# Pool rows of the quiet batches: from selection matmuls to a DRAM table and an adding indirect DMA

## The chip, the core and the metric

The kernel runs on one NeuronCore of a Trainium2 chip. Its five engines work side by side and meet through semaphores: TensorE (PE, matrix products into PSUM), VectorE (DVE), ScalarE (ACT), GpSimd (POOL) and SyncE (SP, which here only issues DMAs). Sixteen DMA engines move data between DRAM and SBUF, for all queues together. The metric is the time of one execution on the device in microseconds, as a median of runs.

## What is computed

The input x has 64 batches of 512 tokens with 512 numbers each; there is a context of 77 patches with 1024 numbers per batch. The first half (call it mix) normalizes each token, projects it, and adds a pool row that is chosen by the token's place in the batch:

```python
h = einsum('bld,ed->ble', rmsnorm(layernorm(x)) * g_res, W_in) + b_in
s = scan over the 77 patches of (rmsnorm(ctx) * g_init)[..., :512]   # decaying sum
plug = clip(cumsum(boundary_mask, axis=1) - 1, 0, 76)                # a patch for each token
x1 = x + tanh(g_xattn) * (h + s[plug])
```

All patch lengths are 4, so the boundaries are tokens 3, 7, ..., 307, and the tokens from 307 on all take patch 76. The second half (experts) routes each token of layernorm(x1) to 2 of 8 experts, whose lists hold 1024 tokens each, filled in order, and adds tanh(g_ffn) times the gated result of the expert to x1. Tokens that find a full list get nothing there.

## The kernel before

Function mix works through the batches in order, four tiles of 128 tokens to a batch; batches come in turns of four (GROUP), since x_in, c_in and x1 have four buffers each. Every product is taken as three, of high and low halves in the type fp32r. A tile goes through these steps: ScalarE normalizes it (norm_tile), TensorE turns it (turn_tile, L480), ScalarE copies the high half (hi_tile), VectorE takes the low half (lo_tile), TensorE projects it by 12 products (project, L503 to L505), and VectorE adds it to x with the gate as a factor, into x1 (add_tile, L756). TensorE turns tile n+1 before it projects tile n.

The pool rows of a batch are 77 rows of 512 and a bias row. They are made one batch ahead: VectorE scales the context (patches), ScalarE and GpSimd take the halves (hi_patch, lo_patch), three products give the rows in ps_d (depool, L489 to L491), ScalarE and VectorE split them again (hi_pool, lo_pool). VectorE makes a one-hot matrix of 77 patches by 512 tokens (onehots) from the plug numbers, which SyncE loads for each batch from DRAM (load_plug). Two products per tile, L522 and L523, then select and add the rows in the same PSUM tile as the projection:

```python
eng.matmul(ps_o[j][:], onehot[k % 2][:, own], pool_hi[k % 2][:], start=False, stop=False)
eng.matmul(ps_o[j][:], onehot[k % 2][:, own], pool_lo[k % 2][:], start=False, stop=True).then_inc(mixed, 1)
```

The first 16 batches are also routed while they pass (route_step, and enter on GpSimd, which scatters the tokens into the lists). VectorE then raises a flag. If no list is open, all engines but SyncE go to a branch without routing (all_full); the batches there are the quiet ones. The order on each engine is that of the code, and each engine waits in that order. For every batch SyncE waits for x1, stores it, and loads x, context and plug of the batch four later. Ahead of the last turn it loads the first expert weights.

GpSimd raises the variance to the power of minus one half for the batch two ahead (root, L403), once VectorE has gathered its statistics in the last tile of the batch at hand (spreads). Between mix and experts all engines meet at a barrier; then SyncE loads the first tokens of the lists (tok, L1047), which TensorE turns at once (L1126). GpSimd later gathers the rows of x1 that an expert adds to (acc, L1086).

## Time and profile before

| | us |
|---|---|
| median of 3 runs (2193.82 to 2197.72) | 2195.02 |
| the profiled execution | 2194.82 |
| its span, first to last instruction | 2193.0 |
| TensorE busy | 2153.1 |
| VectorE busy | 1175.6 |
| ScalarE busy | 834.7 |
| GpSimd busy | 419.6 |

The span is the trace's own time; the execution lasts a little longer at its ends. Mix takes it up to 1098 us, the experts the rest. A product on TensorE is shown longer than it holds the engine, since products overlap: the distance from one start to the next tells the price. The SP queue's rows show how long the issue of a transfer took, not the transfer.

### The profile page before, as it was taken

The page shows a single profiled execution, that of the slowest core. Times are in us where ns is not written, and L with a number is a line of the kernel's source. Part 1 is how long each engine was busy: PE and PEld are TensorE (multiplying, and loading weights), DVE is VectorE, ACT ScalarE, POOL GpSimd, SP SyncE. Part 2 cuts the span into 40 slices and gives each one's busy share as a digit, 9 for nine tenths or more (in the row PEclk, how much of TensorE's full clock was granted, in tenths as well). Part 3 has the DMA queues.
Part 4 walks back from the last instruction along what each step waited for, and adds up shares of the span by engine and source line. Part 5 has one row for each costly group of instructions (what it writes and reads, how often), then busy time and mean ns, then how long its engine had stood idle before and what let it go on. Part 6 is the DMA issues. An engine that isn't in the chain of part 4 may idle for free. (4 is left out here: it accounts for less than half of the span.)

```text
span 2193.0 us, 30597 instructions
## 1 busy us (share of the span) xinstructions
PE 2153.1 (98%) x10461; PEld 1781.6 (81%) x10461; DVE 1175.6 (54%) x2592; ACT 834.7 (38%) x1353; POOL 419.6 (19%) x391
## 2 busy tenths in 40 slices
PE   5999999999999999999989999999999999999998
PEld 4888888888888888888868888888888888888887
DVE  7788787666666766666544243333424334243331
ACT  3565665444444544444333132231313213132230
POOL 2155555111111111111100201102011020210202
PEclk8999999999999999999999999999999999999999
DMA  4466643454545445454351332214222242332301
GB/s 141 137 221 211 230 149 115 165 169 151 181 146 175 156 164 170 149 182 147 114 174 58 130 97 92 91 60 140 77 96 86 72 129 77 99 107 62 121 24 58
DMA packets 161889, 280.90 MB, mean 128 GB/s; under 512 B 23439, under 2 KB 61647, under 8 KB 161775
## 3 DMA queue, kind: packets, MB, share of 16 engines
q1 hardware_dynamic: 140164, 227.09, 32.1%
q0 software_dynamic: 18560, 50.63, 6.6%
q10 hardware_dynamic: 3051, 1.73, 0.3%
q8 instruction: 64, 1.05, 0.2%
q14 instruction: 50, 0.41, 0.1%
HBM read 178.39 MB, written 111.64 MB: 132 GB/s over the span
## 5 line engine op out<-in xcount | busy, mean ns | idle before, releaser
L503 PE MATMUL ps_o<-w_hi,xt_hi 128*128 128x512 f32 x1024 | 424.4, 414 | 0.0
L505 PE MATMUL ps_o<-w_hi,xt_lo 128*128 128x512 f32 x1024 | 403.2, 394 | 0.0
L504 PE MATMUL ps_o<-w_lo,xt_hi 128*128 128x512 f32 x1024 | 400.1, 391 | 0.0
L620 ACT ACTIVATE xt_hi<-ps_t 128x512 fp32r<-128x512 f32 x256 | 152.8, 597 | 451.6 <-PE ps_t L480 451.6
L756 DVE SCALAR_TENSOR_TENSOR x<-ps_o,gate,x_in 128x512 f32<-128x512 f32 x256 | 191.9, 750 | 199.0 <-PE ps_o L523 199.0
L1283 DVE TENSOR_TENSOR prod<-ps_a,silu 128x512 f32<-128x512 f32 x128 | 88.5, 691 | 301.9 <-PE ps_a L1134 280.0
L1091 POOL DMA_INDIRECT out_x<-new,this_ids x64 | 68.3, 1067 | 873.2 <-DVE new L1294 873.2
L505 PEld LDWEIGHTS ps_o<-w_hi,xt_lo 128*128 128x128 f32 x1024 | 192.6, 188 | 44.3
L1225 ACT ACTIVATE h_hi<-prod 128x512 fp32r<-128x512 f32 x128 | 80.9, 632 | 371.0 <-DVE prod L1283 371.0
L504 PEld LDWEIGHTS ps_o<-w_lo,xt_hi 128*128 128x128 f32 x1024 | 194.3, 190 | 34.0
L503 PEld LDWEIGHTS ps_o<-w_hi,xt_hi 128*128 128x128 f32 x1024 | 193.3, 189 | 34.7
L749 DVE TENSOR_TENSOR xt_lo<-ps_t,xt_hi 128x512 fp32r<-128x512 f32 x256 | 176.8, 691 | 75.2 <-ACT xt_hi L620 71.5
L614 ACT ACTIVATE xn<-x_in,shift,scale 128x512 f32<-128x512 f32 x256 | 206.2, 806 | 1.6 <-DVE shift L729 1.6
L1132 PE MATMUL ps_y<-o_hi,h_hi 128*128 128x512 f32 x512 | 205.1, 401 | 0.0
L1132 PE MATMUL ps_g<-t_hi,wv_hi 128*128 128x512 f32 x512 | 200.5, 392 | 1.5 <-DVE t_lo L1245 1.5
L1134 PE MATMUL ps_y<-o_hi,h_lo 128*128 128x512 f32 x512 | 200.2, 391 | 0.0
L1133 PE MATMUL ps_g<-t_lo,wv_hi 128*128 128x512 f32 x512 | 200.2, 391 | 0.0
L1134 PE MATMUL ps_g<-t_hi,wv_lo 128*128 128x512 f32 x512 | 200.1, 391 | 0.0
L1133 PE MATMUL ps_y<-o_lo,h_hi 128*128 128x512 f32 x512 | 199.5, 390 | 0.0
L1132 PE MATMUL ps_a<-t_hi,wv_hi 128*128 128x512 f32 x512 | 199.5, 390 | 0.0
L1134 PE MATMUL ps_a<-t_hi,wv_lo 128*128 128x512 f32 x512 | 199.4, 389 | 0.0
L1133 PE MATMUL ps_a<-t_lo,wv_hi 128*128 128x512 f32 x512 | 199.3, 389 | 0.0
(132 smaller groups left out, 3452.5 us busy)
## 6 DMA issues: line engine op xcount, KB each, us to landing
x_in<-in_x SPq DMA_DIRECT2D x64, 1024.0 KB
out_x<-x SPq DMA_DIRECT2D x63, 1024.0 KB, 5.2
c_in<-in_ctx SPq DMA_DIRECT2D x64, 308.0 KB
tok<-tokens_dram SPq DMA_DIRECT2D x64, 256.0 KB, 2.8
o_raw<-in_W_out SPq DMA_DIRECT2D x64, 256.0 KB, 4.5
weights<-in_W SPq DMA_DIRECT2D x16, 512.0 KB, 3.7
weights<-in_V SPq DMA_DIRECT2D x16, 512.0 KB, 5.4
wv_raw<-in_W SPq DMA_DIRECT2D x16, 512.0 KB, 4.0
```

Source lines behind the costliest of these rows:

```text
L503: eng.matmul(ps_o[j][:], xt_hi[j][:, own], w_hi[:, c, :], start=c == 0, stop=False)
L504: eng.matmul(ps_o[j][:], xt_hi[j][:, own], w_lo[:, c, :], start=False, stop=False)
L505: eng.matmul(ps_o[j][:], xt_lo[j][:, own], w_hi[:, c, :], start=False, stop=False)
L614: eng.activation(xn[t % 2][:], x_in[k][:, t, :], ACT.Identity, bias=shift[k % 2][:, t:t + 1], scale=scale[k % 2][:, t:t + 1]).then_inc(nor ...
L620: eng.activation(xt_hi[j][:], ps_t[j][:], ACT.Copy).then_inc(hi_ready, 1)
L749: eng.tensor_tensor(xt_lo[j][:], ps_t[j][:], xt_hi[j][:].bitcast(F32), ALU.subtract).then_inc(lo_ready, 1)
L756: eng.scalar_tensor_tensor(x1[k][:, t, :], ps_o[t % 2][:], gate[:], x_in[k][:, t, :], ALU.mult, ALU.add).then_inc(x1_ready, 1)
L1132: eng.matmul(out, s_hi, m_hi, start=first, stop=False)
L1133: eng.matmul(out, s_hi, m_lo, start=False, stop=False)
L1134: return eng.matmul(out, s_lo, m_hi, start=False, stop=last)
L1225: eng.activation(h_hi[:, h, s * HALF:(s + 1) * HALF], prod[s][:], ACT.Copy).then_inc(h_hi_ready, 1)
L1283: eng.tensor_tensor(prod[s][:], ps_a[s][:], silu[s][:], ALU.mult).then_inc(prod_ready, 1)
```

## The change

In the quiet branch, from batch 17 on (FIRST_GATHERED), the two selection products of a tile are left out, and with them the split of the pool rows, the one-hot matrix and the load of the plug numbers. ScalarE writes the pool rows with the gate multiplied in (gate_pool) to SBUF, SyncE stores them to one of four tables in DRAM (store_gated), and GpSimd issues four indirect DMAs per batch (add_gathered): each fetches for 128 tokens the row of the table that the token's plug number names, and adds it to x1 in SBUF. SyncE waits for the four (added) before it stores x1; the load of the batch four later now stands ahead of that wait. The bias is part of every pool row. The plug numbers are turned once, by two products and one VectorE step, into row numbers with a token to a partition (plug_rows). SyncE reads the flag as well. Batch 16 still selects by products.

On TensorE, between the third and the fourth tile of the last but one batch, before:

```order
L505 MATMUL ps_o<-w_hi,xt_lo 128x512
L522 MATMUL ps_o<-pool_hi,onehot 128x512
L523 MATMUL ps_o<-pool_lo,onehot 128x512
L480 MATMUL ps_t<-eye,xn 128x128 [waits lo_ready,hi_ready,normed]
L480 MATMUL ps_t<-eye,xn 128x128 x3
L489 MATMUL ps_d<-patch_hi,decay_hi 78x512 [waits pool_hi_ready,pool_lo_ready,patch_lo_ready,patch_hi_ready]
L490 MATMUL ps_d<-patch_lo,decay_hi 78x512
L491 MATMUL ps_d<-patch_hi,decay_lo 78x512
```

and after (L553 is the transposes, L565 to L567 the pool products, L579 to L581 the projection):

```order
L580 MATMUL ps_o<-w_lo,xt_hi 128x512
L581 MATMUL ps_o<-w_hi,xt_lo 128x512
L553 MATMUL ps_t<-eye,xn 128x128 [waits lo_ready,hi_ready,normed]
L553 MATMUL ps_t<-eye,xn 128x128 x3
L565 MATMUL ps_d<-patch_hi,decay_hi 77x512 [waits gated_ready,patch_lo_ready,patch_hi_ready]
L566 MATMUL ps_d<-patch_lo,decay_hi 77x512
L567 MATMUL ps_d<-patch_hi,decay_lo 77x512
```

The pair L522, L523 is gone from in front of the transposes, and the pool products wait for gated_ready (ScalarE's copy of the rows before) where they waited for both halves.

On SyncE, from the last turns before (the loop's body has the same order, with the loads of x, context and plug after each store):

```order
L384 DMA out_x<-x_2 128x4x512 [waits x1_ready]
L379 DMA out_x<-x_3 128x3x512 [waits x1_ready]
L381 DMA out_x<-x_3 128x512 [waits x1_ready]
L343 UNCONDITIONAL_BRANCH
L1042 UNCONDITIONAL_BRANCH [waits barrier_Pool_Activation_PE_DVE_SP_release]
L1047 DMA tok<-tokens_dram 128x512 x4
```

and the same place after:

```order
L414 DMA pool_dram<-early 77x512 [waits gated_ready]
L427 DMA out_x<-x_2 128x4x512 [waits added2,x1_ready]
L427 DMA out_x<-x_3 128x3x512 [waits added3,x1_ready]
L427 DMA out_x<-x_3 128x512
L442 UNCONDITIONAL_BRANCH [waits plug_loaded3,plug_loaded2,plug_loaded1]
L1191 UNCONDITIONAL_BRANCH [waits barrier_Pool_Activation_PE_DVE_SP_release]
L1196 DMA tok<-tokens_dram 128x512 x4
```

The stores of the last batch wait for added3, and both its parts stand behind that wait; the barrier and the token loads stand behind them.

On SyncE, a quiet batch after, in the middle of the stage (pool_dram is the table, early the buffer of the gated rows):

```order
L427 DMA out_x<-x_1 128x4x512 [waits added1]
L414 DMA pool_dram<-early 77x512 [waits gated_ready]
L367 DMA x_in<-in_x 128x4x512 [waits x1_ready]
L368 DMA c_in<-in_ctx 77x1024
L427 DMA out_x<-x_2 128x4x512 [waits added2]
```

Before, a batch was the store, then the loads; the store now stands behind the loads and behind the gathers, and in front of the next table.

The diff, cut to what the steps need:

```diff
-        def turns(eng, turn, after, rest=None):
+        def turns(eng, turn, quiet_batch, after, rest=None):
 
 
             for g in range(ROUTED):
...
-                turn(LAST, False, True)
+                for b in range(GROUP * ROUTED, BATCH):
+                    quiet_batch(b, b % GROUP)
...
+                def store_halves(b, k, row_tiles):
+                    eng.wait_ge(x1_ready, TPB * (b + 1) - 1)
+                    eng.dma_start(row_tiles[:, 0:TPB - 1], x1[k][:, 0:TPB - 1]).then_inc(x1_stored[k], DMA)
+                    eng.wait_ge(x1_ready, TPB * (b + 1))
+                    eng.dma_start(row_tiles[:, TPB - 1:], x1[k][:, TPB - 1:]).then_inc(x1_stored[k], DMA)
...
-                turn(0)
-                with eng.Fori(1, LAST) as g:
+                def store_gated(b):
+
+                    eng.wait_ge(gated_ready, b - FIRST_GATHERED + 1)
+                    eng.dma_start(pool_dram[b % GROUP], gated_pool[b % 2]).then_inc(gated_stored[b % 2], DMA)
+
+                def gathered_batch(b, k):
+                    row_tiles = x1_dram[b].rearrange("(t p) d -> p t d", p=P)
+                    if b + 1 < BATCH:
+                        store_gated(b + 1)
+                    eng.wait_ge(x1_ready, TPB * (b + 1))
+                    if b + GROUP < BATCH:
+                        load(b + GROUP, k)
+                    if b >= FIRST_GATHERED:
+                        eng.wait_ge(added[k], added_of(b))
+                    halves_of_last = (slice(0, TPB - 1), slice(TPB - 1, TPB)) if b == BATCH - 1 else (slice(0, TPB),)
+                    for own in halves_of_last:
+                        eng.dma_start(row_tiles[:, own], x1[k][:, own]).then_inc(x1_stored[k], DMA)
+
...
+                for g in range(ROUTED):
                     turn(g)
-
-                eng.wait_ge(w_lo_ready, KC)
-                load_quarter(eng, io, shared.weights[:].rearrange("p (m c h) -> p m c h", m=2, c=KC), 0, 0, shared.first_loaded)
-                turn(LAST, last=True)
+                eng.wait_ge(flag_ready, FLAGS)
+                flag = eng.value_load(active[0:1, 0:1], min_val=0, max_val=1)
+                with eng.If(flag > 0):
+                    with eng.Fori(ROUTED, LAST) as g:
+                        turn(g)
+                    load_first_quarter()
+                    turn(LAST, last=True)
+                with eng.Else():
+                    for b in range(GROUP * ROUTED, BATCH):
+                        if b == GROUP * LAST:
+                            load_first_quarter()
+                        gathered_batch(b, b % GROUP)
+                    for i in range(1, GROUP):
+                        eng.wait_ge(plug_loaded[i], DMA * (ROUTED + 1))
...
+                def add_gathered(b, k):
+
+                    hold(eng, gated_stored[b % 2], stored_of(b), passed)
+                    for t in range(TPB):
+                        hold(eng, x1_ready, TPB * b + t + 1, passed)
+                        column = t // 2 * BATCH + b
+                        eng.indirect_dma_start(
+                            x1[k][:, t, :], None, pool_dram[k], bass.IndirectOffsetOnAxis(plug_rows[:, t % 2, column:column + 1], 0),
+                            bounds_check=PATCHES - 1, oob_is_err=True, compute_op=ALU.add).then_inc(added[k], DMA)
+
+                def quiet_batch(b, k):
+                    if b == FIRST_GATHERED:
+                        hold(eng, plug_rows_ready, 1, passed)
+                    if b + 1 < BATCH:
+                        lo_patch(b + 1, (k + 1) % GROUP)
+                    if b + 2 < BATCH:
+                        root(b + 2, (k + 2) % GROUP)
+                    if b >= FIRST_GATHERED:
+                        add_gathered(b, k)
...
-                def depool(b, k):
+                def depool(b, k, quiet=False):
 
...
-                    wait_count(eng, pool_hi_ready, b)
-                    wait_count(eng, pool_lo_ready, b)
...
+                    if isinstance(b, int) and b > FIRST_GATHERED and quiet:
+                        eng.wait_ge(gated_ready, b - FIRST_GATHERED)
+                    else:
+                        wait_count(eng, pool_hi_ready, b)
+                        wait_count(eng, pool_lo_ready, b)
...
+                def project(n, t, between, last=False):
...
-                        eng.matmul(ps_o[j][:], xt_lo[j][:, own], w_hi[:, c, :], start=False, stop=False)
+                        mm = eng.matmul(ps_o[j][:], xt_lo[j][:, own], w_hi[:, c, :], start=False, stop=last and c == KC - 1)
...
+                    if last:
+                        mm.then_inc(mixed, 1)
...
+                        for h in range(2):
+                            mm = eng.matmul(ps_turned[:, h * P:(h + 1) * P], plug[:, h * P:(h + 1) * P], eye16[:],
+                                            start=True, stop=True, skip_group_check=True)
+                        mm.then_inc(plug_turned, 1)
...
+                def quiet_batch(b, k):
+                    for t in range(TPB):
+                        n = TPB * b + t
+                        end = b == BATCH - 1
+                        if not (end and t == TPB - 1):
+                            turn_tile(n + 1, (t + 1) % 2)
+                        if t == TPB - 1 and not end:
+                            depool(b + 1, k + 1, quiet=True)
+                        if b < FIRST_GATHERED:
+                            mix_tile(n, b, k, t, lambda: None)
+                        else:
+                            project(n, t, lambda: None, last=True)
...
+                def gate_pool(row):
+
+                    eng.wait_ge(pooled, row + 1)
+                    if row >= FIRST_GATHERED + 2:
+                        eng.wait_ge(gated_stored[row % 2], stored_of(row - 2))
+                    eng.activation(gated_pool[row % 2], ps_d[0:PATCHES, :], ACT.Copy, scale=gate[0:PATCHES, :]).then_inc(gated_ready, 1)
...
+                        if t == TPB - 1 and not end:
+                            if b + 1 < FIRST_GATHERED:
+                                hi_pool(b + 1, nk)
+                            else:
+                                gate_pool(b + 1)
...
                                 if not end:
                                     lo_pool(b + 1, nk)
+                            if isinstance(n, int) and n == TPB - 1:
+                                eng.wait_ge(plug_turned, 1)
+                                eng.tensor_scalar(plug_rows[:], ps_turned[:, 0:2 * P].rearrange("p (h j) -> p h j", h=2), 1.0, 1.0,
+                                                  ALU.max, ALU.subtract).then_inc(plug_rows_ready, 1)
                             add_tile(n, g, k, t)
...
+                def quiet_batch(b, k):
+                    nk, ak = (k + 1) % GROUP, (k + 2) % GROUP
+                    end = b == BATCH - 1
+                    for t in range(TPB):
+                        n = TPB * b + t
+                        if not (end and t == TPB - 1):
+                            lo_tile(n + 1, (t + 1) % 2)
+                        if b + 2 < BATCH:
+                            stats(b + 2, (b + 2) // GROUP + 1, ak, (t,))
+                        if t == 0 and not end:
+                            shifts(b + 1, nk)
+                            patches(b + 1, nk)
+                            if b + 1 < FIRST_GATHERED:
+                                onehots(b + 1, (b + 1) // GROUP + 1, nk)
+                        if t == TPB - 1:
+                            if b + 2 < BATCH:
+                                spreads(b + 2, ak)
+                            if b + 1 < FIRST_GATHERED:
+                                lo_pool(b + 1, nk)
+                        add_tile(n, b // GROUP, k, t)
```

## Rows read from the trace of the kernel before

**Rows 1.** The page, parts 1 and 2: busy us and share of each engine; the granted clock.

```profile
PE 2153.1 (98%) x10461; PEld 1781.6 (81%) x10461; DVE 1175.6 (54%) x2592; ACT 834.7 (38%) x1353; POOL 419.6 (19%) x391
...
PEclk8999999999999999999999999999999999999999
```

**Rows 2.** The entries into the token lists: count, ns, first and last start.

```profile
L418 POOL DMA_INDIRECT tokens_dram<-rows,slot x104: 972/973/1292, 114.5 to 372.3; - x104
```

**Rows 3.** TensorE in order of time, a quiet tile: start, us, operation.

```profile
700.27 0.40 PE L522 MATMUL ps_o<-pool_hi,onehot 78*128 78x512 f32 x1
700.51 0.39 PE L523 MATMUL ps_o<-pool_lo,onehot 78*128 78x512 f32 x1
700.74 0.60 PE L480 MATMUL ps_t<-eye,xn 128*128 128x128 f32 x4
...
703.94 0.40 PE L522 MATMUL ps_o<-pool_hi,onehot 78*128 78x512 f32 x1
704.17 0.39 PE L523 MATMUL ps_o<-pool_lo,onehot 78*128 78x512 f32 x1
704.41 0.60 PE L480 MATMUL ps_t<-eye,xn 128*128 128x128 f32 x4
```

**Rows 4.** Groups by line, shapes apart: busy us, mean ns, idle before.

```profile
L522 PE MATMUL ps_o<-pool_hi,onehot 78*128 78x512 f32 x256 | 101.4, 396 | 0.0
```

**Rows 5.** SyncE's queue in order of time, two batches' stores: start, us of issue.

```profile
701.86 0.42 SPq L384 DMA_DIRECT2D out_x<-x  x1
702.47 0.40 SPq L348 DMA_DIRECT2D x_in<-in_x  x1
...
717.20 0.42 SPq L384 DMA_DIRECT2D out_x<-x  x1
```

**Rows 6.** VectorE in order of time, a batch's first tile.

```profile
702.00 0.69 DVE L749 TENSOR_TENSOR xt_lo<-ps_t,xt_hi 128x512 fp32r<-128x512 f32 x1 [0.32 <-ACT xt_hi L620]
...
703.94 0.48 DVE L741 TENSOR_SCALAR onehot<-p_in,rank 77x512 fp32r<-77x512 f16 x1
704.67 0.75 DVE L756 SCALAR_TENSOR_TENSOR x<-ps_o,gate,x_in 128x512 f32<-128x512 f32 x1 [0.26 <-PE ps_o L523]
```

**Rows 7.** GpSimd in order of time, one quiet batch.

```profile
704.77 1.29 POOL L407 TENSOR_TENSOR patch_lo<-patch,patch_hi 78x512 fp32r<-78x512 f32 x1 [3.78 <-ACT patch_hi L608]
715.16 1.17 POOL L403 TENSOR_TENSOR scale<-spread,half 128x5 f32<-128x5 f32 x1 [9.10 <-DVE spread L724]
```

**Rows 8.** GpSimd in order of time, the scatters of a routed batch.

```profile
343.77 0.98 POOL L418 DMA_INDIRECT tokens_dram<-rows,slot  x1 [0.30 <-issue]
345.06 0.97 POOL L418 DMA_INDIRECT tokens_dram<-rows,slot  x1 [0.30 <-issue]
```

**Rows 9.** DMA, 701 to 717 us in 40 slices: busy tenths, GB/s; queue 1.

```profile
DMA  0000499999989999999978653000000000100000
GB/s 0 0 0 0 184 369 384 343 374 261 210 179 215 292 394 374 374 410 410 399 297 297 197 159 108 0 0 0 0 0 0 0 0 0 41 0 0 0 0 0
...
q1 hardware_dynamic: 1232, 2.49, 46.9%
```

**Rows 10.** DMA queues of the page: packets, MB, share of 16 engines.

```profile
q0 software_dynamic: 18560, 50.63, 6.6%
```

**Rows 11.** TensorE in order of time, from one stage to the next.

```profile
1098.24 0.40 PE L523 MATMUL ps_o<-pool_lo,onehot 78*128 78x512 f32 x1
1103.35 1.85 PE L1126 MATMUL e_ps_t<-eye,tok 128*128 128x128 f32 x8 [4.71 <-DMA tok<-tokens_dram]
```

**Rows 12.** SyncE's queue in order of time, the same place.

```profile
1096.22 0.37 SPq L379 DMA_DIRECT2D out_x<-x  x1
1099.45 0.35 SPq L381 DMA_DIRECT2D out_x<-x  x1
1100.36 7.79 SPq L1047 DMA_DIRECT2D tok<-tokens_dram  x8
```

**Rows 13.** The experts' plain gathers, 1500 to 1700 us: issue to landing.

```profile
DMA to landing us min/median/max: 3.4/3.5/6.7
```

More of the change, by code:

```diff
@@ L133, in mix @@
         pos = sb("pos", [P, SEQ // 2], F16)
-        is_end = [sb(f"is_end{i}", [P, SEQ // 2], F16) for i in range(MARKS)]
+        early = sb("early", [P, MARKS * SEQ // 4])
+        is_end = [early[:, i * SEQ // 4:(i + 1) * SEQ // 4].bitcast(F16) for i in range(MARKS)]
         eye16 = sb("eye16", [P, P], F16)
@@ L259, in mix @@
         onehot_ready = sem("onehot_ready")
+        plug_turned = sem("plug_turned")
+        plug_rows_ready = sem("plug_rows_ready")
+        gated_ready = sem("gated_ready")
+        gated_stored = [sem(f"gated_stored{i}") for i in range(2)]
+        added = [sem(f"added{i}") for i in range(GROUP)]
         passed = sem("passed_mix")
@@ L285, in mix @@
         plug_dram = nc.dram_tensor("plug_dram", [BATCH, SEQ], F16, kind="Internal").ap()
+        pool_dram = [nc.dram_tensor(f"pool_dram{i}", [PATCHES, D], F32, kind="Internal").ap() for i in range(GROUP)]
         LOADS = [
@@ L298, in mix @@
         ROUTED = 4
+        FIRST_GATHERED = GROUP * ROUTED + 1
+        FLAGS = 1
         ENTRIES = TOP_K * TPB * DMA
@@ L329, in all_full @@
             def all_full():
-                for g in range(ROUTED, LAST):
-                    turn(g, False, False)
-                turn(LAST, False, True)
+                for b in range(GROUP * ROUTED, BATCH):
+                    quiet_batch(b, b % GROUP)
             flagged(still_open, all_full)
@@ L467, in fill_lists @@
                     eng.wait_ge(blanked, DMA * EXPERTS * ET)
-                turns(eng, turn, after, fill_lists)
+                turns(eng, turn, quiet_batch, after, fill_lists)
                 eng.drain()
@@ L540, in route_step @@
                         wait_count(eng, r_copied, TPB * r + q)
+                        if isinstance(r, int) and r == 0 and q == 0:
+                            eng.wait_ge(plug_rows_ready, 1)
                         for c in range(KC):
@@ L556, in add_marks @@
                     eng.wait_ge(marked, p + 1)
-                    eng.matmul(ps_m[:, 0:SEQ // 2], eye16[:], is_end[i][:], start=first, stop=last,
+                    eng.matmul(ps_m[:, 0:SEQ // 2], eye16[:], is_end[i], start=first, stop=last,
                                skip_group_check=True).then_inc(mark_added, 1)
@@ L591, in after @@
                         route_step(b, k, t)
-                turns(eng, turn, after)
+                turns(eng, turn, quiet_batch, after)
             @block.scalar
@@ L690, in after @@
                         route_step(b // GROUP, b, k, t)
-                turns(eng, turn, after)
+                turns(eng, turn, quiet_batch, after)
             @block.vector
@@ L942, in turn, with quiet_batch @@
                         hold(eng, flag_ready, g - ROUTED + 2, passed)
+                def quiet_batch(b, k):
+                    nk, ak = (k + 1) % GROUP, (k + 2) % GROUP
+                    end = b == BATCH - 1
+                    for t in range(TPB):
+                        n = TPB * b + t
+                        if not (end and t == TPB - 1):
+                            lo_tile(n + 1, (t + 1) % 2)
+                        if b + 2 < BATCH:
+                            stats(b + 2, (b + 2) // GROUP + 1, ak, (t,))
+                        if t == 0 and not end:
+                            shifts(b + 1, nk)
[8 more added lines that the diff above has]
+                        add_tile(n, b // GROUP, k, t)
                 def after(b, k):
@@ L955, in free_slots @@
                                              ALU.mult, ALU.add).then_inc(free_ready, 1)
-                turns(eng, turn, after, free_slots)
+                turns(eng, turn, quiet_batch, after, free_slots)
 def experts(nc, io, x1_dram, tokens_dram, shared):
```

58 lines of the change are left out of this document (36 added, 22 removed).

## The prediction

> **What bounds the kernel now.** I read the busy line and the clock line of the page first [rows 1]: TensorE is busy for 2153.1 us of 2193.0, at a granted clock of 9 tenths or more in every slice but the first. The reader is to see that no other engine comes near it, VectorE, the next, having 54%. The profiled execution took 2194.82 us, its span 2193.0 and 1.8 around it. It stands 0.2 us under the median of 2195.02, so I make the sum against 2194.8 and correct nothing.
>
> Next, whether the changed branch runs at all. The entries into the token lists are 104, eight to a batch, and the last starts at 372.3 us [rows 2]: after 13 batches the lists are full, the flag closes routing after batch 15, and batches 16 to 63 are quiet. The new form holds from batch 17 on: 47 batches, 188 tiles.
>
> Then one quiet tile in order of time [rows 3]. The two selection products start at 700.27 and 700.51, the four transposes at 700.74; the next pair starts at 703.94 and 704.17, its transposes at 704.41. A product lasts 0.39 us by its own row, but the next starts 0.23 after it, so spacing, not duration, is the price. The tile takes 704.41 - 700.74 = 3.67 us, the pair 0.47 of it. There is no idle time before any of these rows: a product taken out comes straight off the time, as long as nothing else becomes late. The 256 first products of the pair have one mean, 396 ns, so the tile stands for all [rows 4]. The store of one batch is issued 15.34 us after that of the batch before [rows 5], which is the batch's period.
>
> **Part 1: the selection products go.** 188 tiles x 0.47 = 88 us (87.4 to 89.3, as the starts are read to 0.01 us). A batch then wants 15.34 - 4 x 0.47 = 13.46 us of TensorE. The three products that make the pool rows stay, 77 columns wide in place of 78, which changes nothing.
>
> What is late next? On VectorE the low half of the next tile starts at 702.00 and lasts 0.69 [rows 6]; the projection that reads it comes after the transposes at 704.41, now 703.94. That leaves over a microsecond. In the first tile of a batch the one-hot row (703.94, 0.48 us) and in the last the split of the pool rows leave this engine. They were under the cover of TensorE, so they pay nothing themselves; they only make the cover thicker. ScalarE copies the pool rows out with the gate as a scale, where it copied them without: the same instruction, nothing.
>
> **Part 2: four adding gathers per batch on GpSimd.** In its row the root for batch b+2 stands ahead of the gathers of batch b, and it starts when the last tile is nearly done (715.16, for 1.17) [rows 7]. So all four go out in a heap at the batch's end. The trace has no adding DMA. The nearest rows are the plain scatters, 0.98 us each with 0.30 between them [rows 8]: 4 x 1.28 = 5.1 us. Queued behind them is the low half of the patch rows of batch b+2, 1.29 us long [rows 7], for which TensorE waits three tiles into the batch. Before, a batch starts on TensorE at 700.74 + 15.34 = 716.08 and the root ends at 716.33. With the last tile 0.47 shorter that is 0.7 into the batch; 0.7 + 5.1 + 1.29 = 7.1 us. The pool products come at 3 x 3.20 + 0.35 = 9.95. So 2.8 us are spare, 0.7 for each gather: at up to 1.68 us apiece nothing is lost. I take no cost; the upper end is twice the row, 1.96, which with its gap overruns by 4 x 0.28 = 1.1 us a batch, 53 us in all.
>
> **Part 3: the traffic.** In the 16 us around one batch's transfers queue 1 moves 2.49 MB and holds 46.9% of the sixteen engines, 7.50 us or 3.01 us per MB; its best slices carry 410 GB/s, 2.44 us per MB [rows 9]. The change drops the one-hot source (0.08 MB) and adds the table's store (0.16): 2.57 MB, 6.3 to 7.7 us. The gathers bring 1.05 MB. A plain gather costs 2.86 us per MB (6.6% of 2193.0 us for 50.63 MB) [rows 10], 3.0 us a batch; that is the lower end, 8.9 to 10.9 in all. An add must fetch the old row, fetch the table's row and write the sum. If a second fetch counts as one more pass, the batch wants 11.4 to 14.05 us; if the write counts apart too, 13.9 to 17.2. TensorE wants 13.46. I take two passes, since in a plain transfer fetch and write are already one price, and a value inside its 11.4 to 14.05, because the slices at 410 GB/s are those in which loads and a store run together, as they will all the time. So TensorE stays the bound, but by little; this is the weakest step.
>
> The Trainium skill, DMA: Bandwidth & Descriptors, Rules for kernel authors, says that an accumulating DMA reads its destination and writes it later; by that the second fetch is real, and its sum would be the two passes, 11.4 to 14.05. No run here shows it yet.
>
> All these transfers have a cover. The load of batch b+4 is issued when batch b is added, as now, [rows 5] and is first used two batches on, at least 13.5 us later. On SyncE a new wait stands: for the gathers, with the store of x1, the table store of b+2 and then the next load behind it. The buffer of x1 is wanted again only after three batches, the table after one. Nobody waits while the gathers land within about 13 us.
>
> Most tokens past 307 of a batch read the same table row, 205 of 512. The nearest row is the one-hot source, one line read by 77 partitions at the end of the burst [rows 9]: there the rate falls 197, 159, 108, but the busy digits fall with it (6, 5, 3), so an engine keeps its rate. I add nothing.
>
> **Part 4: the end of the stage.** Here the cover is gone. TensorE ends at 1098.24 and starts the experts at 1103.35, when the first tokens have landed [rows 11]. SyncE stores the last tile at 1099.45 and asks for tokens at 1100.36, after the engines have met [rows 12]. Now the last tile's gather must land first: an indirect gather lands 3.4 to 6.7 us after issue, median 3.5 [rows 13]. Then two stores are issued, not one: 0.6. The token loads stand in the same queue behind 1.05 MB and not 0.26: 0.79 x 2.44 = 1.9 us. Together 6.0 us, bounds 4.0 (the stores hidden) and 9.7 (6.7 + 0.6 + 0.79 x 3.01). At the start, two small products and one VectorE step turn the row numbers, once: 0.5 us, by two spacings of 0.23.
>
> **Sum.** 2194.8 - 88 + 6.0 + 0.5 = 2113.3 us.
>
> **The rivals.** First, another resource becomes the bound, between the two periods. For it speaks that two passes at the mean price make 14.05 us: 47 x (14.05 - 13.46) = 28 us back, 2141. GpSimd at 1.96 us per gather gives 2113 + 53 = 2166. Against it, the full-rate slices and the 2.8 us spare. It fills 2121 to 2190.
>
> Second, slower than before: the adding gather is far dearer than a copy, since each row is fetched, added and written in turn with little overlap. Its place is the sixteen DMA engines in the quiet stretch. It decides once a batch's transfers last over 15.34 us, that is once the 1.05 MB take 15.34 - 7.7 = 7.6 us (2.5 plain gathers) at the mean price, or 15.34 - 6.3 = 9.0 (3.0) at full rate. At four passes the batch is 16.5 to 20.4 us, 1.2 to 5.1 over the present period, and the time 2194.8 + 47 x 1.2 + 6.5 = 2258 to 2194.8 + 47 x 5.1 + 6.5 = 2441. The load that VectorE waits for is then what is late. For it: no row shows an adding DMA, and three passes end at 17.2. Against it: the plain gather next to it is as cheap as a load.
>
> Third, the branch isn't taken and nothing changes, 2195. The 104 entries speak against it.
>
> **How the numbers follow.** TensorE stays the bound, 2105 to 2121 by the bounds of part 4 and the pair: 0.60. Another bound between the periods: 0.20. Slower by the adding DMA: 0.17. No change: 0.03. The range leaves out the slower case and the very top of the second: 2105 to 2185. Faster by over 0.2% (4.4 us, about what a measurement of this kernel can tell from no change): 0.80; same 0.03; slower 0.17.
>
> **What would show it.** In the profile after, stores of x1 issued every 13.46 us in the quiet stretch with no idle time on TensorE show parts 1 to 3 right; The selection products of each kind should count 68, not 256. Idle TensorE before the pool products, put down to the low half of the patch, means GpSimd. Idle time behind VectorE, which itself waits for a load, means traffic, and the DMA share then stands near full. The gap before the experts' first transposes should grow from 4.7 to about 10.7 us. I am wrong if the period stays at 15 or above, or if an adding gather takes GpSimd over 1.68 us.

## The result

The changed kernel takes 2187.49 us (median of 20 runs, 2180.89 to 2194.45) against 2195.67 (20 runs of the kernel before): a ratio of 0.9963, 95% interval 0.9954 to 0.9973. It is faster by 0.37%. The forecast was 2113 us in a range of 2105 to 2185; the median lies 2.5 us above the range's top. The profiled execution took 2189.74 us with a span of 2187.9, so against the sum of 2113.3 some 76 us are missing.

The page after, parts 1 to 3, answers to [rows 1] and [rows 10].

```profile
PE 2089.7 (96%) x10087; PEld 1720.8 (79%) x10087; DVE 1125.6 (51%) x2497; ACT 837.0 (38%) x1353; POOL 726.3 (33%) x579
...
PEclk8999999999999999999989999999999999999999
DMA  4466643899999989999851422224222232332301
...
q0 software_dynamic: 45632, 99.92, 19.7%
```

TensorE works 63 us less, and no longer without a gap. GpSimd's queue moved 49.3 MB more (47 batches of 1.05 MB); its share of the engines' span rose from 6.6% to 19.7%.

TensorE in order of time, a quiet batch in which nothing is late, answers to [rows 3]:

```profile
693.43 0.60 PE L553 MATMUL ps_t<-eye,xn 128*128 128x128 f32 x4
...
706.90 0.60 PE L553 MATMUL ps_t<-eye,xn 128*128 128x128 f32 x4
```

From transposes to transposes the batch takes 13.47 us, where part 1 said 13.46. ScalarE's square of the context runs once a batch; its first and last row between 420 and 1020 us, of 40, give the real period:

```profile
421.29 1.05 ACT L701 ACTIVATE squares<-c_in 77x1024 f32<-77x1024 f32 x1
...
1015.66 1.06 ACT L701 ACTIVATE squares<-c_in 77x1024 f32<-77x1024 f32 x1 [2.61 <-DMA c_in<-in_ctx]
```

(1015.66 - 421.29) / 39 = 15.24 us: nearly the 15.34 of before. These 39 periods x (15.24 - 13.46) = 69 us; with 4.7 us more than forecast at the stage's end that is 74 of the missing 76. What was waited for, 400 to 1000 us (us in all, times, longest), and the stretch itself (busy us by engine, clock, DMA share, GB/s):

```profile
ACT squares L701 <- DMA c_in<-in_ctx: 72.8, 24, 5.3
DVE tile_stats L837 <- DMA c_in<-in_ctx: 72.2, 24, 5.3
...
PE ps_t L553 <- ACT xn L711: 41.5, 22, 4.0
```

```profile
SPq L427 <- DMA x<-pool_dram,plug_rows: 456.0, 39, 14.3
```

```profile
400.00:1000.00 600.00, 558.31 (x2666) 450.94 (x2665) 373.72 (x793) 292.54 (x475) 357.90 (x239) 0.97 0.94 238
```

TensorE waits for ScalarE, which is behind a load: x and context come too late, up to 5.3 us. No row has TensorE waiting for the low half of the patch rows or for the copy of the pool rows, ahead of its pool products.

Not all of TensorE's loss there is idle time. It is idle for 41.7 us of the 600; its 2666 products would take 536 us at the rate of the kernel e2 below (2983 in 600 us), and they took 558. So some 22 us, an estimate from these rows, are products that ran slower: the granted clock averages 0.97 there, and around a wait of 3.49 us that ends at 518.42 it stands at its lower level, 1.2 GHz (0.50 of the upper):

```profile
518.42 1.12 PE L553 MATMUL ps_t<-eye,xn 128*128 128x128 f32 x4 [3.49 <-ACT xn L711]
```

```profile
517.40:524.20 6.80, 5.78 (x16) 4.72 (x17) 3.23 (x5) 2.27 (x4) 1.13 (x1) 0.50 1.04 253
```

In e1, e2, e5, e10 and e12 below, where the long waits are gone, the clock is at 1.00 in this stretch and this part comes back too; no run separates the two.

Where the load stands, SyncE's queue shows; it answers to [rows 5]. The first gather of that batch, from GpSimd's order of time, and the statistics that read the load, from VectorE's, follow.

```profile
709.09 0.41 SPq L427 DMA_DIRECT2D out_x<-x  x1
709.54 0.45 SPq L414 DMA_DIRECT2D pool_dram<-early  x1
710.04 0.41 SPq L367 DMA_DIRECT2D x_in<-in_x  x1
710.50 1.76 SPq L368 DMA_DIRECT2D c_in<-in_ctx  x1
724.98 0.41 SPq L427 DMA_DIRECT2D out_x<-x  x1
```

```profile
707.83 1.61 POOL L513 DMA_INDIRECT x<-pool_dram,plug_rows  x1 [0.19 <-issue]
```

```profile
724.92 0.69 DVE L837 BATCH_NORM_STATS2 tile_stats<-x_in 128x6 f32<-128x512 f32 x1 [2.58 <-DMA c_in<-in_ctx]
```

SyncE waits some 12 us for the gathers (456.0 / 39) and then issues everything in one clump: store of x1, table store, load. The context issued at 710.50 is there at 724.92, 14.4 us later. The gathers that begin at 707.83 are all down at 724.98, 17.15 us later.

### The profile page after: what moved, and what is told of

Read it like the earlier page. It is cut to its first block and busy times, and to the rows that moved or that the text cites. A ratio compares the mean times of both kernels' runs of the same rounds, so it can differ in the third digit from the quotient of the medians.

```text
span 2187.9 us, 29704 instructions
## 1 busy us (share of the span) xinstructions
PE 2089.7 (96%) x10087; PEld 1720.8 (79%) x10087; DVE 1125.6 (51%) x2497; ACT 837.0 (38%) x1353; POOL 726.3 (33%) x579
## 3 DMA queue, kind: packets, MB, share of 16 engines
q0 software_dynamic: 45632, 99.92, 19.7%
## 5 line engine op out<-in xcount | busy, mean ns | idle before, releaser
L579 PE MATMUL ps_o<-w_hi,xt_hi 128*128 128x512 f32 x1024 | 430.4, 420 | 0.0
L581 PE MATMUL ps_o<-w_hi,xt_lo 128*128 128x512 f32 x1024 | 409.3, 400 | 0.0
L580 PE MATMUL ps_o<-w_lo,xt_hi 128*128 128x512 f32 x1024 | 407.4, 398 | 0.0
L513 POOL DMA_INDIRECT x<-pool_dram,plug_rows x188 | 304.3, 1619 | 58.2 <-issue 50.1
L581 PEld LDWEIGHTS ps_o<-w_hi,xt_lo 128*128 128x128 f32 x1024 | 196.6, 192 | 45.0
L579 PEld LDWEIGHTS ps_o<-w_hi,xt_hi 128*128 128x128 f32 x1024 | 197.4, 193 | 36.5
L837 DVE BATCH_NORM_STATS2 tile_stats<-x_in 128x6 f32<-128x512 f32 x256 | 174.7, 685 | 82.4 <-DMA c_in<-in_ctx 82.4
L456 POOL TENSOR_TENSOR scale<-spread,half 128x5 f32<-128x5 f32 x64 | 77.8, 1216 | 389.8 <-DVE spread L848 389.8
L553 PE MATMUL ps_t<-eye,xn 128*128 128x128 f32 x1024 | 158.2, 278 | 49.9 <-ACT xn L711 48.1
L553 PEld LDWEIGHTS ps_t<-eye,xn 128*128 128x128 f32 x1024 | 127.5, 143 | 92.2 <-ACT xn L711 60.1
```

What stands on the lines that cost most here:

```text
L513: eng.indirect_dma_start(x1[k][:, t, :], None, pool_dram[k], bass.IndirectOffsetOnAxis(plug_rows[:, t % 2, column:column + 1], 0), bounds_ ...
L553: mm = eng.transpose(ps_t[j][:, c * P:(c + 1) * P], xn[j][:, c * P:(c + 1) * P], eye[:])
L579: eng.matmul(ps_o[j][:], xt_hi[j][:, own], w_hi[:, c, :], start=c == 0, stop=False)
L580: eng.matmul(ps_o[j][:], xt_hi[j][:, own], w_lo[:, c, :], start=False, stop=False)
L581: mm = eng.matmul(ps_o[j][:], xt_lo[j][:, own], w_hi[:, c, :], start=False, stop=last and c == KC - 1)
L837: eng.bn_stats(tile_stats[k % 2][:, t, :], x_in[k][:, t, :]).then_inc(stats_done, 1)
```

## The experiments

All of them change only the quiet batches. "Period" is worked out as above from the first and last square of the context between 420 and 1020 us; "landing" is the mean time from the issue of the context's load to the start of the square that waited for it, over the squares that did wait.

| kernel | time, us | ratio to before (95%) | period | waited for the load | landing |
|---|---|---|---|---|---|
| changed kernel | 2187.49 | 0.9963 (0.9954-0.9973) | 15.24 | 26 of 40 | 14.4 |
| e1 gathers copy, no add | 2118.2 | 0.9647 (0.9627-0.9666) | 13.51 | 14 of 42 | 12.8 |
| e2 gathers' wait and store one batch late | 2120.84 | 0.9656 (0.9640-0.9672) | 13.48 | none | - |
| e3 a quarter of x loaded | 2134.55 | 0.9721 (0.9695-0.9748) | 13.85 | 14 of 42 | 11.4 |
| e5 gathers copy, VectorE adds | 2115.52 | 0.9631 (0.9615-0.9647) | 13.48 | none | - |
| e4 last batch without gathers | 2179.16 | 0.9916 (0.9895-0.9937) | 15.07 | 29 of 40 | 14.4 |
| e6 as e2, 0.52 MB more a batch | 2131.68 | 0.9702 (0.9685-0.9718) | 13.78 | 35 of 42 | 15.7 |
| e7 as e5, last stores from ScalarE | 2114.82 | 0.9631 (0.9615-0.9647) | 13.48 | none | - |
| e8 wait, store, load | 2155.88 | 0.9815 (0.9799-0.9832) | 14.50 | 32 of 42 | 13.4 |
| e10 wait, load, store | 2122.42 | 0.9668 (0.9652-0.9684) | 13.53 | 11 of 42 | 11.9 |
| e9 load from ScalarE | 2209.5 | 1.0069 (1.0047-1.0090) | 15.52 | 25 of 39 | 13.7 |
| e11 wait, load, store, table | 2240.15 | 1.0215 (1.0187-1.0242) | 16.28 | none | - |
| e12 wait, table, load, store | 2121.24 | 0.9660 (0.9644-0.9676) | 13.62 | 20 of 42 | 11.9 |

**First round: full engines (A) or order (B).** A says that the sixteen DMA engines are full, because an added row costs twice a copied one. B says that they have room and the load is late because it stands behind SyncE's wait for the gathers.

e1, the add taken out:

```diff
-  bounds_check=PATCHES - 1, oob_is_err=True, compute_op=ALU.add).then_inc(added[k], DMA)
+  bounds_check=PATCHES - 1, oob_is_err=True).then_inc(added[k], DMA)
```

> The gathers stay where they are but copy in place of adding; the output thus lacks the projected part of the quiet batches, nothing else is left out. Theory A (the sixteen DMA engines are full because an adding row takes them twice as long as a copied one): a batch's transfers fall from 14.1 to about 11.0 us, under TensorE's 13.47, the DMA share from 0.94 to about 0.80, and 47 batches go from 15.0 to 13.47 us: 2187 - 72 = 2115 us, 2108 to 2122. Theory B (the engines have room; the loads are late because they stand behind SyncE's wait for the gathers): the wait and the order stay, the gathers land somewhat sooner, 2140 to 2175 us.

e2, the same traffic in another order (`store_added(b)` holds the wait for the gathers of b and the store of its x1):

```diff
     if b + GROUP < BATCH:
         load(b + GROUP, k)
-    if b >= FIRST_GATHERED:
-        eng.wait_ge(added[k], added_of(b))
...
-        eng.dma_start(row_tiles[:, own], x1[k][:, own]).then_inc(x1_stored[k], DMA)
+    if b == GROUP * ROUTED:
+        eng.dma_start(row_tiles, x1[k][:]).then_inc(x1_stored[k], DMA)
+    elif b > FIRST_GATHERED:
+        store_added(b - 1)
```

> SyncE's wait for the gathers of a batch and its store go behind the load that follows one batch later; no load stands behind gathers that have just been issued. Traffic is the same. Theory A: the engines still need 14.1 us a batch, so at best 2187 - 47 x 0.9 = 2145 us, 2145 to 2190. Theory B: the loads are in time, TensorE's 13.47 us a batch come back: 2115 us, 2108 to 2122.

e3, less traffic in the old order, one tile of x loaded for four:

```diff
...
-                        load(b + GROUP, k)
+                        load(b + GROUP, k, 1)
```

> In the quiet batches x is loaded for one tile of four; the three others use what an earlier batch left, so the output is not the reference's. The order on SyncE and the adding gathers stay. Theory A: 0.79 MB less is about 2.3 us less, 11.8 us a batch, under TensorE's 13.47: 2115 us, 2108 to 2125, DMA share about 0.85. Theory B: the smaller loads still stand behind the same wait; a part comes back: 2140 to 2180 us.

e5, the whole result without an adding DMA:

```diff
-  x1[k][:, t, :], None, pool_dram[k], bass.IndirectOffsetOnAxis(plug_rows[:, t % 2, column:column + 1], 0),
-  bounds_check=PATCHES - 1, oob_is_err=True, compute_op=ALU.add).then_inc(added[k], DMA)
+  rows[k][:, t, 0:D], None, pool_dram[k], bass.IndirectOffsetOnAxis(plug_rows[:, t % 2, column:column + 1], 0),
+  bounds_check=PATCHES - 1, oob_is_err=True).then_inc(added[k], DMA)
...
+  eng.tensor_tensor(x1[k][:, t, :], x1[k][:, t, :], rows[k][:, t, 0:D], ALU.add).then_inc(x1_full, 1)
```

> The gathers copy into the buffers of the routed rows, idle by then, ahead of the root on GpSimd; VectorE adds them to x1 one batch later (four instructions of about 0.69 us a batch), and the store follows that. The full result is computed. Theory A: 11.0 us of transfers a batch, VectorE 9.1 + 2.8 = 11.9 us, both under TensorE's 13.47: 2110 us, 2100 to 2120, with the gap before the experts back to about 6 to 8 us since the last gathers no longer follow the last tile. Theory B expects the same, as the loads no longer wait for gathers. If VectorE cannot hold the extra work, 2130 to 2160.

e1 came to 2118.2, as A had it, and e2 to 2120.84, as B had it. e2 decides more: it moves all that the changed kernel moves. Its stretch from 400 to 1000 us, then that of e5, in the columns of above:

```profile
400.00:1000.00 600.00, 600.00 (x2983) 491.86 (x2982) 420.00 (x883) 324.91 (x531) 408.25 (x269) 1.00 1.01 266
```

```profile
400.00:1000.00 600.00, 600.00 (x2983) 491.87 (x2982) 519.06 (x1062) 325.14 (x531) 312.40 (x268) 1.00 0.79 266
```

TensorE has no gap in either, at DMA shares of 1.01 and 0.79 (the share is of packets' time, which can overlap, so it goes past one). Full engines alone are not the cause; e3, with 0.79 MB less a batch in the old order, came between what A and B had forecast and regains less than e2 does with all of the traffic. Nor is the order alone: e1 keeps it and loses next to nothing, its load landing in 12.8 us and not 14.4. It takes both, the adding gathers' second pass and the order. How much room the engines have left in e2 can't be seen from this.

**e6: how much room is left?** e2 with half of x loaded once more, into the idle `rows` buffers:

```diff
                         load(b + GROUP, k)
+                        if b >= MORE_FROM:
+                            load_more(b + GROUP, k)
...
```

> The kernel with the store one batch late (2120.8 us) and 36 extra loads, one a batch from batch 24 on, of half of x (0.52 MB) into buffers that idle there; nothing reads them. At 2.86 us a MB that is 1.5 us of the sixteen engines a batch. If the two-pass price of the adding gather has used up the room (13.47 us a batch, DMA share about 1.0 there), each batch gets longer by 0.8 to 1.5 us: 2150 to 2175 us. If the engines have 1.5 us or more of room, as my 11.4 us a batch from the lower price would say, the time stays at 2118 to 2126.

Neither case came: 36 such batches cost 10.8 us over e2, and the period went from 13.48 to 13.78. Of 1.5 us more engine time (0.52 MB at 2.86), 1.2 found room. I estimate from that some 12.3 us of engine time a batch in e2, inside the 11.4 to 14.05 of the prediction, and under TensorE's 13.47. It is an upper bound if the engines still have room in e6, where the load is late again (35 of 42 squares wait for it).

**The end: e4 and e7.** The gap between the stages, TensorE's and GpSimd's rows and SyncE's, in the changed kernel (they answer to [rows 11] and [rows 12]):

```profile
1082.96 0.39 PE L581 MATMUL ps_o<-w_hi,xt_lo 128*128 128x512 f32 x1
1098.79 1.97 PE L1275 MATMUL e_ps_t<-eye,tok 128*128 128x128 f32 x8 [15.44 <-DMA tok<-tokens_dram]
```

```profile
1079.55 1.56 POOL L513 DMA_INDIRECT x<-pool_dram,plug_rows  x1 [5.33 <-DMA pool_dram<-early]
...
1085.18 1.56 POOL L513 DMA_INDIRECT x<-pool_dram,plug_rows  x1 [0.31 <-issue]
```

```profile
1080.91 11.80 SPq L427 DMA_DIRECT2D out_x<-x  x3
1096.03 4.23 SPq L1196 DMA_DIRECT2D tok<-tokens_dram  x5
```

The gathers of the last batch began 5.33 us late, behind its table row, and the last was issued at 1085.18, 1.8 us after TensorE's end. In e4 the last batch has none.

```diff
...
-                    if b >= FIRST_GATHERED:
+                    if FIRST_GATHERED <= b < BATCH - 1:
                         add_gathered(b, k)
```

> The last batch gets no gathers, so its 512 tokens lack their projected pool row; all else is as in the changed kernel. It prices the end of the stage. If TensorE's 15.4 us before the first expert transpose are the chain pool row, gathers, store of x1, token loads, the gap falls to 5 to 7 us (4.7 in the kernel before) and the time by 8 to 10 us, to 2177 to 2180. Rival: the gap is the token loads behind the stores that still run anyway, and it stays above 11 us, the time above 2183.

```profile
1087.62 1.97 PE L1276 MATMUL e_ps_t<-eye,tok 128*128 128x128 f32 x8 [7.50 <-DMA tok<-tokens_dram]
```

The gap falls from 15.44 to 7.50 and the time by 8.3 us: that chain is most of what the end costs. It stays in e2, e10 and e12, whose gaps are 15.3 to 15.7 us. e7 tries to shorten the end in e5, whose gap is 9.94; the two stores of the last batch go from SyncE's program to ScalarE's:

```diff
-                    if b == BATCH - 1:
-                        store_added(b)
...
+                        if end and t == TPB - 1:
+                            store_last(b)
...
```

> The kernel in which VectorE adds copied rows (2115.5 us), with the last batch's two stores issued from ScalarE's queue, so that SyncE reaches the token loads of the next stage sooner. If the 9.9 us gap there is the token loads behind 1 MB of stores in SyncE's queue, the gap falls to 5 to 7 us and the time by 3 to 5 us, to 2110 to 2113. If the sixteen engines are simply busy with the stores, or the stage's end waits for the last store's issue all the same, it stays at 9 to 10 us and 2115.

```profile
1020.86 1.97 PE L1307 MATMUL e_ps_t<-eye,tok 128*128 128x128 f32 x8 [9.27 <-DMA tok<-tokens_dram]
```

9.27 instead of 9.94, and a time that can't be told from that of e5. The token loads went out no sooner, 4.0 us after TensorE's end against 3.8 in e5: the issue of the stores on SyncE is not what holds them. What does wasn't tried.

**Second round: which part of the order?** e2 changed two things, the batch whose gathers are waited for and what stands ahead of the load. e8 and e10 split them: both wait for the gathers of b - 1 ahead of the load; e8 stores ahead of the load, e10 behind it. In both the table store goes out earlier, ahead of the wait.

e8, against e2:

```diff
-                    if b + GROUP < BATCH:
-                        load(b + GROUP, k)
                     if b == GROUP * ROUTED:
                         eng.dma_start(row_tiles, x1[k][:]).then_inc(x1_stored[k], DMA)
                     elif b > FIRST_GATHERED:
                         store_added(b - 1)
+                    if b + GROUP < BATCH:
+                        load(b + GROUP, k)
```

> As the kernel with the store one batch late, but SyncE waits for the gathers of the batch before and issues that store ahead of the load: the load still stands behind a store of 1 MB and behind a wait for gathers, only those of one batch earlier. If it is the wait for this batch's gathers that made the load late, the time is that of the late store, 2118 to 2128. If the load's place in the queue behind the store decides, most of the loss comes back: 2150 to 2185.

e10, against e2:

```diff
+                    if b > FIRST_GATHERED:
+                        eng.wait_ge(added[(b - 1) % GROUP], added_of(b - 1))
                     if b + GROUP < BATCH:
                         load(b + GROUP, k)
```

> The kernel with the store one batch late (2120.8 us), with the wait for the gathers of the batch before put ahead of the load, and the store left behind it. It splits the 35 us between that kernel and the one where wait and store both stand ahead of the load (2155.9 us), in which SyncE waited 4.3 us a batch for those gathers. If the wait makes the load late, 2140 to 2160 us; if the store of 1 MB ahead of the load in the queue does, 2118 to 2130.

e8 gave back a half of the gain, e10 nearly none. SyncE's wait in e10 (400 to 1000 us):

```profile
SPq L429 <- DMA x<-pool_dram,plug_rows: 181.7, 42, 6.4
```

4.3 us a batch, as in e8, and next to no harm, though the load is now issued 1.8 us after the square that opens the batch (the mean), where e2 issues it 0.4 us ahead of it. So B in its simple form falls: a wait of this length does not cost by itself; what stands between it and the load does. In e9 the load doesn't stand behind the wait at all; it leaves SyncE's program for ScalarE's:

```diff
-                    if b + GROUP < BATCH:
-                        load(b + GROUP, k)
...
+                        if t == 0 and GROUP * ROUTED <= b - 1 < BATCH - GROUP:
+                            eng.wait_ge(x1_ready, TPB * b)
+                            load(eng, b - 1 + GROUP, (k - 1) % GROUP)
```

> The changed kernel with the loads of the quiet batches issued from ScalarE's queue at the start of the next batch; SyncE still waits for the gathers of its batch, stores x1 and the table row after it, as in the changed kernel. If what costs is that the load stands behind SyncE's wait, the batch falls to about 13.5 us though that wait stays: 2115 to 2130 us. If the late store of x1 or the late table store has a part in it, or the full engines, more than 20 us stay: 2140 to 2187.

B's forecast fails, and so does the other one: 2209.5, slower than before. ScalarE's queue in order of time:

```profile
672.93 1.74 ACTq L697 DMA_DIRECT2D c_in<-in_ctx  x1
...
686.96 1.06 ACT L703 ACTIVATE squares<-c_in 77x1024 f32<-77x1024 f32 x1 [1.75 <-DMA c_in<-in_ctx]
```

In a queue of its own, beside the store of x1 and the gathers in theirs, the load still lands 14.0 us after its issue (13.7 in the mean), and it is issued 1.9 us after the square that opens the batch (the mean): together 15.6 us, about the period. As it is issued 1.0 us later than in the changed kernel, e9 alone does not settle B; the swap below does. It leads to theory C: the load's landing is the term. With the traffic of the changed kernel it takes 13.4 to 14.4 us behind or beside the rest of the batch's transfers (e8, e9, the changed kernel), and 11.9 ahead of the store in the same queue (e10).

**The swap: e11 and e12.** Both keep SyncE's wait for the gathers ahead of everything, as in the changed kernel, and turn the order of the clump behind it. (The wait for x1 of the next batch, which stood ahead of the load alone, moves ahead of the clump with it.) The changed kernel has store of x1, table store, load there; e11 has load, store of x1, table store; e12 has table store, load, store of x1.

e11, against e10, takes the table store from ahead of the wait to the end of the clump:

```diff
-                    if b + 1 < BATCH:
+                    if b == GROUP * ROUTED:
                         store_gated(b + 1)
                     eng.wait_ge(x1_ready, TPB * (b + 1))
                     if b > FIRST_GATHERED:
                         eng.wait_ge(added[(b - 1) % GROUP], added_of(b - 1))
                     if b + GROUP < BATCH:
                         load(b + GROUP, k)
...
                         store_added(b - 1)
+                    if GROUP * ROUTED < b < BATCH - 1:
+                        store_gated(b + 1)
```

> The changed kernel with one swap in SyncE's queue: in each round the load of x and context is issued ahead of the store of x1 and the table store instead of behind them; the wait for the gathers still stands ahead of all three, as late as before. Theory C, formed on the last runs: what lengthens the batch is the load's own landing, 14.4 us when 1.2 MB of stores stand ahead of it and the adding gathers run beside it; ahead of the stores it lands in 12 us or less and the batch falls to 13.5 to 13.6 us: 2118 to 2130 us. Theory B, the load stands behind the wait for the gathers: the wait is still there, 2180 to 2190. If the table store's place behind the wait costs the 32 us by which the kernel with wait, store, load in that order lies under the changed one, 2145 to 2165.

Slower, 2240.15, and none of the 37 squares waits for the load: C was right on the load and blind to the table store, now last. SyncE's clump and the gathers that need its table row:

```profile
649.72 0.40 SPq L367 DMA_DIRECT2D x_in<-in_x  x1
650.15 0.45 SPq L368 DMA_DIRECT2D c_in<-in_ctx  x1
650.64 0.41 SPq L421 DMA_DIRECT2D out_x<-x  x1
651.09 0.79 SPq L414 DMA_DIRECT2D pool_dram<-early  x1
```

```profile
665.93 1.61 POOL L525 DMA_INDIRECT x<-pool_dram,plug_rows  x1 [3.81 <-DMA pool_dram<-early]
```

The 0.16 MB of the table row landed 14.8 us after their issue, behind 2.4 MB, and the gathers began 3.81 us late. Theory D, in words: gathers, wait, clump and the next user of its last transfer form a loop.

e12, against e11:

```diff
                         eng.wait_ge(added[(b - 1) % GROUP], added_of(b - 1))
+                    if GROUP * ROUTED < b < BATCH - 1:
+                        store_gated(b + 1)
                     if b + GROUP < BATCH:
                         load(b + GROUP, k)
...
                         store_added(b - 1)
-                    if GROUP * ROUTED < b < BATCH - 1:
-                        store_gated(b + 1)
```

> The changed kernel with only the order of SyncE's clump behind the wait for the gathers turned: table store, load, store of x1 (the changed kernel: store of x1, table store, load; the kernel before this one: load, store of x1, table store, 2240 us). Theory D: a loop over two batches, gathers of a batch (17.0 us from the first issue to the last landing), SyncE's wait, then whatever in the clump a later batch needs; what stands last of it lands 14 us or more later, and half the loop's sum is the batch. With the two that others need first and the store of x1, which nobody needs, last, the table row lands within 8 us and the load within 12.5, half the sum is under 13.5 us, and the time is 2118 to 2130 us though SyncE waits as before. Theory B (the wait itself, or all behind it, costs): 2175 us or more. If the table store must stand ahead of the wait: 2145 to 2165.

```profile
697.43 0.29 SPq L414 DMA_DIRECT2D pool_dram<-early  x1
697.76 0.40 SPq L367 DMA_DIRECT2D x_in<-in_x  x1
698.20 1.40 SPq L368 DMA_DIRECT2D c_in<-in_ctx  x1
699.64 0.62 SPq L421 DMA_DIRECT2D out_x<-x  x1
```

```profile
SPq L413 <- DMA x<-pool_dram,plug_rows: 501.3, 44, 14.0
```

2121.24 us. SyncE waits longer than in the changed kernel (501.3 us in 44 waits against 456.0 in 39), the bytes are the same, and 66 us are gone. The load is even issued later, 1.9 us after the square that opens the batch (the mean) against 0.9, but it lands in 11.9 us and not 14.4. So B falls, and the order behind the wait is shown to be what cost. The one transfer that no one waits for soon, the store of x1, now stands last. D forecast the time rightly, but not by its own sum: 17.0 us for the gathers and 12.5 for the load halve to 14.75, not to under 13.5. That the gathers and the clump form a loop is argued from e11's rows; its arithmetic stays open.

Of the kernels that compute the whole result, e2, e10 and e12 reach 0.966 to 0.967 of the kernel before by order alone and can't be told apart; the best is e5, or e7 beside it, at 0.963.

## Why the prediction missed

**Part 1 was right.** The undisturbed batch takes 13.47 us, and where no load is late the mean period is 13.48 (e2, e5).

**Part 2 was right in its verdict, low in its price.** The gather takes GpSimd 1.57 us (the median; 1.62 in the mean), not 0.98, with 0.30 between as before. That is under the 1.68 that the working allowed, and no row shows the pool products waiting.

```profile
L513 POOL DMA_INDIRECT x<-pool_dram,plug_rows x188: 1542/1574/2092, 393.4 to 1085.2; - x188
...
DMA to landing us min/median/max: 4.5/9.2/13.5
```

**Part 3's price held, its cover did not.** The 49.3 MB took 19.7% of 2187.9 us less 6.6% of 2193.0, 286 us: 5.8 us per MB, twice the plain 2.86. In e1 the same gathers without the add bring the queue's share to 13.7% of 2116.7 us, which makes 2.9 us per MB by the same working:

```profile
q0 software_dynamic: 33600, 99.92, 13.7%
```

That is the two passes that I took. I called this the weakest step; it wasn't. (The sums of part 3 price the gathers at 2.44 to 3.01 us per MB and not at the 2.86 that it names; at 2.86, two passes are 12.3 to 13.7 us a batch, around TensorE's 13.46.)

The Trainium skill (DMA: Bandwidth & Descriptors, Rules for kernel authors) says that an accumulating DMA reads its destination and writes it later. The trace agrees, with 5.8 us per MB against 2.9 without the add.

The step that failed is the cover: "Nobody waits while the gathers land within about 13 us." They land 17 us after the first is issued. And that is not enough of an answer: in e12 SyncE waits as long, and the period is 13.62. The sentences ahead of it name the order, "the store of x1, the table store of b+2 and then the next load behind it", and say that the load is first used "at least 13.5 us later"; but the sum gave the load no landing time. It is 14.4 us there, since with the adding gathers nearly a whole batch's transfers, some 12 us of engine time by the estimate from e6, are under way between its issue and its end; with plain gathers in the same order it is 12.8 (e1). A load that is issued 0.9 us after the square that opens a batch (the mean of the 40) and lands 14.4 us later can't feed a batch of 13.47. Ahead of the store it lands in 11.9 (e10, e12). So the batch was not 13.46 us but 15.24, and the sign that the prediction gave for being wrong, a period of 15 or above, came.

**Part 4 was mis-sized.** The gap grew to 15.44, not 10.7. The chain was the one described (e4 takes 7.9 us of it away), but three of its terms were longer. The last gather was issued 1.8 us after TensorE's end, since the gathers had begun 5.33 us late, behind a table row that stood in the same clump. It landed 6.6 us later, at 1091.81, when SyncE's stores go out, and not 3.5. And between the last store's row and the token loads, at 1096.03, lay 3.3 us and not the 0.6 of before. The 1.9 us for their place behind the stores did not show: from the issue of the token loads to their first use it took 2.8 us, before 3.0.

```profile
1091.81 0.91 SPq L427 DMA_DIRECT2D out_x<-x  x2
1096.03 0.84 SPq L1196 DMA_DIRECT2D tok<-tokens_dram  x2
```

**The rivals.** The time, 2187.5, lies in the field of the first one, "another bound between the periods", yet by neither of its mechanisms: GpSimd's gather stayed under 1.68 us in the mean, and in e2 the engines carry the same traffic at 13.48 us a batch. The second, four passes, didn't come. Its sentence that the load VectorE waits for would then be late is what happened, at two passes and from the order.

## What to carry to other kernels

When a transfer is put under a cover, write down for each transfer in the clump who needs it next, when it is issued and how long it takes to land with all the others under way; a buffer's slack counts from the issue, and a busy queue can eat all of it. Behind a wait, order the transfers by who needs them first: here one store moved from the front of three to the back was worth 66 us. And before a DMA is made to do an engine's addition, ask whether an engine has the time: VectorE, 0.68 us a tile here, did it, and the gathers then took half the DMA time.

## What the runs showed of the hardware

An adding gather of 128 rows of 2 KB holds GpSimd for 1.57 us, the same gather without the add 1.02 (e1: `1006/1019/1539` ns), and in the sixteen engines it counts 5.8 us per MB against 2.9. A separate issuing queue gave the load no precedence: beside the others it landed as late (13.7 us, e9) as behind them (13.4 in e8, 14.4 in the changed kernel). TensorE ran without a gap at a DMA share of 1.01 (e2), so a full share is no sign in itself that the engines wait. The granted clock, whose upper level is 2.4 GHz, stood at 1.00 of it from 400 to 1000 us in e2, where TensorE never waited, and at 0.97 in the changed kernel, where it waited up to 4.0 us at a time and the clock fell to the lower level, 1.2 GHz, as from 517.4 to 524.2 us.
